# Two small attentions inside a fused kernel: order of transposes, products and softmax sums on TensorE, three filler matmuls, and the place of one GpSimd add

**Profile.** The page is one execution under the profiler, slowest core; times in us unless marked ns, Lnnn a source line. Parts: engine busy times, 40 slices in busy tenths (PEclk is TensorE's granted clock), DMA queues, the critical chain, the costliest instruction groups (busy, mean ns, idle before and its releaser), DMA issues.

```text
span 142.7 us, 2322 instructions
## 1 busy us (share of the span) xinstructions
PE 121.1 (85%) x899; PEld 81.7 (57%) x905; DVE 76.9 (54%) x209; ACT 47.8 (34%) x116; POOL 17.1 (12%) x39
## 2 busy tenths in 40 slices
PE   5799999997869697799899999876998878975953
PEld 1647578694269354455499998522435544534552
DVE  1708548968990413712470000449455789746991
ACT  4227449863100131811520000168878211024001
POOL 1295295031000000010000000060000000000000
PEclk9999999985687999789999999999999999997799
DMA  4996000389999900000000000000000000000001
GB/s 127 337 388 262 0 0 5 83 197 185 186 179 177 171 8 0 0 0 0 0 5 0 0 5 0 0 0 0 0 5 0 5 2 0 0 5 0 0 0 37
DMA packets 11383, 8.44 MB, mean 59 GB/s; under 512 B 1133, under 2 KB 10605, under 8 KB 11373
## 3 DMA queue, kind: packets, MB, share of 16 engines
q1 hardware_dynamic: 11085, 8.08, 25.4%
q10 hardware_dynamic: 288, 0.22, 0.5%
HBM read 3.97 MB, written 0.13 MB: 29 GB/s over the span
## 4 chain that ended last, share of the span: by engine, by line
PE 66%; DVE 19%; ACT 8%; issue 3%; DMA 2%; ACTq 0%; DVEq 0%
PE ps L1186 12%; PE ps L1215 5%; PE ps L915 4%; PE ps L1094 4%; PE ps L980 3%; PE ps L1077 3%; PE ps L1292 3%; DMA w_sb<-in_w 2%; DVE big L821 2%; PE ps L1149 2%; PE ps L1017 2%; PE ps L1007 2%; PE ps L1351 2%; PE ps L1140 2%; PE ps L958 1%
## 5 line engine op out<-in xcount | busy, mean ns | idle before, releaser
L915 PE MATMUL ps<-ones_bf 128*128 128x512 bf16 x73 | 21.5, 437 | 2.0 <-POOL ones_bf L299 1.3
L1186 PE MATMUL ps<-u,big 128*128 128x256 f16 (+15 forms) x192 | 17.8, 253 | 0.6 <-ACT u L523 0.6
L1186 PEld LDWEIGHTS ps<-u,big 128*128 128x128 f16 x192 | 17.7, 196 | 0.8 <-issue 0.8
L915 PEld LDWEIGHTS ps<-ones_bf 128*128 128x128 bf16 x79 | 8.4, 112 | 10.1 <-issue 4.0
L821 DVE SCALAR_TENSOR_TENSOR big<-pT,ps 128x512 f32<-128x512 f32 x16 | 10.4, 684 | 5.9 <-ACT pT L537 5.9
L537 ACT ACTIVATE pT<-ps,wl 128x512 f32<-128x512 f32 x16 | 10.1, 690 | 1.1 <-PE ps L1256 0.7
L797 DVE TENSOR_TENSOR ys<-ps,segm 128x256 f32<-128x256 f32 x1 | 0.4, 425 | 13.8 <-PE ps L1186 13.8
L1094 PE MATMUL ps<-c_sb,wprod 128*128 128x128 f32 x36 | 5.9, 342 | 2.1 <-DVE wprod L742 2.1
L1215 PE MATMUL ps<-big,xa 128*66 128x512 f32 x16 | 7.5, 592 | 0.0
L1094 PEld LDWEIGHTS ps<-c_sb,wprod 128*128 128x128 f32 x36 | 5.7, 255 | 2.5 <-issue 2.5
L392 ACT ACTIVATE sq<-ps 128x256 f32<-128x256 f32 x1 | 0.4, 383 | 19.6 <-PE ps L949 19.6
(11 more groups left out here) (293 smaller groups left out, 221.7 us busy)
## 6 DMA issues: line engine op xcount, KB each, us to landing
big<-gtap SPq DMA_DIRECT2D x32, 128.0 KB, 3.8
w_sb<-in_w SPq DMA_DIRECT2D x1, 644.0 KB, 5.8
mstu_sb<-in_mstu SPq DMA_DIRECT2D x1, 512.0 KB, 3.9
c_sb<-in_c SPq DMA_DIRECT2D x1, 429.5 KB, 5.1
c_sb<-in_c SPq DMA_DIRECT2D x1, 384.0 KB, 5.9
c_sb<-in_c SPq DMA_DIRECT2D x1, 296.0 KB, 5.7
wmlp_sb<-in_wmlp SPq DMA_DIRECT2D x2, 128.0 KB, 5.5
dwbd_sb<-in_dwbd SPq DMA_DIRECT2D x1, 256.0 KB
```

The lines of the kernel that those rows point to most:

```text
L915: t.matmul(bank(free), ones_bf[:, 0:P], ones_bf[:, :], start=True, stop=True)
L1186: mm = t.matmul(yv[:, :, j:NA], ftap_j[:, tap_part, j, :], u4[:, u_part, :, 0:NA - j], start=(tap_part == u_part == j == 0), stop=(u_part ...
```

**Timings so far.**

| | before |
|---|---|
| time, median of 2 runs | 144.31 us (143.41 to 145.2) |
| profiled execution: time, span | 144.48 us, 142.7 us |
| busy PE, DVE, ACT, POOL | 121.1, 76.9, 47.8, 17.1 us |
| chain that ended last, shares | PE 66%, DVE 19%, ACT 8%, issue 3%, DMA 2% |
| filler matmuls (L915), all | 73, 21.5 us busy |
| granted TensorE clock, 7 to 30 us | 1.00 |
| granted TensorE clock, 30 to 34, 34 to 38, 42 to 50 us | 0.65, 0.50, 0.82 |
| granted TensorE clock, 56 to 60, 60 to 64, 64 to 70 us | 0.82, 0.76, 1.00 |

**Computes.**

```python
# first attention: 4 batches, 32 channels, N = 256 pixels
q = jnp.einsum('bcn,dc->bdn', xf, wq) + bq[None, :, None]
k = jnp.einsum('bcn,dc->bdn', xf, wk) + bk[None, :, None]
v = jnp.einsum('bcn,oc->bon', xf, wv) + bv[None, :, None]
scores = jnp.einsum('bdn,bdm->bnm', q, k) / scale
attn = jax.nn.softmax(scores, axis=2)
out = jnp.einsum('bcm,bnm->bcn', v, attn).reshape(B, C, H, W)
x = gamma[0] * out + x
...
# second attention, on tokens after a layer norm
scores = jnp.where(causal, jnp.einsum('bqd,bkd->bqk', q, k) / jnp.sqrt(jnp.float32(d)), -jnp.inf)
weights = jax.nn.softmax(scores.astype(jnp.float32), axis=-1)
out = jnp.einsum('bqk,bkd->bqd', weights, v)
```

**Change tried.**

- The three fillers ahead of the first attention's scores are gone.
- In both attentions the transposes of all four batches stand first in TensorE's queue. Then come the first products of batches 0, 1 and 2, the spread of the sums, their second products, and last the two products of batch 3.
- The sums are spread on TensorE straight from their column of `psum`, broadcast over 32 columns as the weights, with one matmul for each batch and half (8 instead of 2). The tile `rex` and GpSimd's two copies into it are gone.
- VectorE takes the reciprocal of the sums before it waits for the transposes of batch 3, not after.
- GpSimd's add on `w3_sb` (128x1024) stands later in its queue, and waits for `enh`, the convolution block's result.

```diff
@@ gpsimd
-            pool.wait_ge(s("prob0"), 1)
-            g.tensor_copy(rex[:, :, :, :], psum[:, :, :, None].broadcast_to([P, NH, B, C])).then_inc(s("rex"), 1)
...
-            pool.wait_ge(s("in_g"), landed["in_g"])
-            g.tensor_scalar(w3_sb[:, WQ:WE], w3_sb[:, WQ:WE], col[:, COL_ONE:COL_ONE + 1], None, ALU.add
-                            ).then_inc(s("w3"), 1)
...
-            pool.wait_ge(s("prob2"), 1)
-            pool.wait_ge(s("rex_ps"), NH)
-            g.tensor_copy(rex[:, :, :, :], psum[:, :, :, None].broadcast_to([P, NH, B, C])).then_inc(s("rex"), 1)
+            pool.wait_ge(s("in_g"), landed["in_g"])
+            pool.wait_ge(s("enh"), 1)
+            g.tensor_scalar(w3_sb[:, WQ:WE], w3_sb[:, WQ:WE], col[:, COL_ONE:COL_ONE + 1], None, ALU.add
+                            ).then_inc(s("w3"), 1)
@@ vector (the same with pT2_ps and prob2 in the second attention)
             for b in range(B):
-                dve.wait_ge(s("pT0_ps"), b + 1)
                 if b == 3:
                     dve.wait_ge(s("p0"), B)
                     v.reciprocal(psum[:, :, :], psum[:, :, :]).then_inc(s("prob0"), 1)
+                dve.wait_ge(s("pT0_ps"), b + 1)
@@ tensor
-            def spread_sums(nth, k):
-
-                pe.wait_ge(s("rex"), nth)
+            def spread_sums(k):
+
                 for h in range(NH):
-                    t.matmul(bank(k, 128 * h, 128 * h + 128), rex[:, h, :, :].rearrange("p b c -> p (b c)"), ident,
-                             start=(h == 0), stop=True, skip_group_check=True).then_inc(s("rex_ps"), 1)
+                    for b in range(B):
+                        mm = t.matmul(ps[32 * b:32 * b + 32, k, 128 * h:128 * h + 128],
+                                      psum[:, h, b:b + 1].broadcast_to([P, C]), ident, start=(h == 0), stop=True,
+                                      tile_position=(0, 32 * b), skip_group_check=True)
+                mm.then_inc(s("rex_ps"), 1)
...
-            keep_clock(3, 0)
...
+            def attend0(b, m):
+
+                return t.matmul(ps[32 * b:32 * b + 32, 6, 0:N], vtok[:, m, b, :], pT[:, b, m, :],
+                                start=(m == 0), stop=(m == 1), tile_position=(0, 32 * b), skip_group_check=True)
-            turn0(0)
-            turn0(1)
-            turn0(2)
-            attend0(0)
-            turn0(3)
-            attend0(1)
-            attend0(2)
-            spread_sums(1, 4)
-            attend0(3)
+            for b in range(B):
+                turn0(b)
+            pe.wait_ge(s("pT0"), 3)
+            for b in range(3):
+                attend0(b, 0)
+            pe.wait_ge(s("prob0"), 1)
+            spread_sums(4)
+            for b in range(3):
+                attend0(b, 1)
+            pe.wait_ge(s("pT0"), 4)
+            attend0(3, 0)
+            pe.wait_ge(s("pT0_b"), 1)
+            attend0(3, 1).then_inc(s("o0"), 1)
...
@@ the second attention: turn2, attend2 and spread_sums(5) in the same new order
```

More of the change, by code:

```diff
@@ L132, in build @@
         psum = sb("psum", [P, NH, B])
-        rex = sb("rex", [P, NH, B, C])
         rgt = sb("rgt", [P, N])
@@ L456, in _ @@
             a.activation(pT[:, 3, 1, :], bank(2, 0, N), ACT.Copy).then_inc(s("pT0_b"), 1)
-            act.wait_ge(s("rex_ps"), NH)
+            act.wait_ge(s("rex_ps"), 1)
             a.activation(rgt[:, :], bank(4, 0, N), ACT.Copy, scale=col[:, COL_GAMMA:COL_GAMMA + 1]).then_inc(s("rgt"), 1)
@@ L517, in _ @@
             a.activation(pT[:, 3, 1, 0:128], bank(2, 0, 128), ACT.Copy).then_inc(s("pT2_b"), 1)
-            act.wait_ge(s("rex_ps"), 2 * NH)
+            act.wait_ge(s("rex_ps"), 2)
             a.activation(rgt[:, :], bank(5, 0, N), ACT.Copy).then_inc(s("rgt"), 1)
@@ L765, in _ @@
             for b in range(B):
-                dve.wait_ge(s("pT2_ps"), b + 1)
                 if b == 3:
@@ L769, in _ @@
                     v.reciprocal(psum[:, :, :], psum[:, :, :]).then_inc(s("prob2"), 1)
+                dve.wait_ge(s("pT2_ps"), b + 1)
                 cols_b = 384 if b < 3 else N
@@ L1141, in turn2, with attend2 @@
                 mm.then_inc(s("pT2_ps"), 1)
[L1143 to L1163, removed]
+            def attend2(b, m):
+                return t.matmul(ps[32 * b:32 * b + 32, 6, 128 * m:N], vtok[:, m, b, :],
+                                pT[:, b, :, :].rearrange("p h n -> p (h n)")[:, 256 * m:256 + 128 * m],
+                                start=(m == 0), stop=(m == 1), tile_position=(0, 32 * b), skip_group_check=True)
+            for b in range(B):
+                turn2(b)
+            pe.wait_ge(s("pT2"), 3)
+            for b in range(3):
+                attend2(b, 0)
+            pe.wait_ge(s("prob2"), 1)
+            spread_sums(5)
+            for b in range(3):
+                attend2(b, 1)
+            pe.wait_ge(s("pT2"), 4)
+            attend2(3, 0)
+            pe.wait_ge(s("pT2_b"), 1)
+            attend2(3, 1).then_inc(s("o2"), 1)
             keep_clock(7, 0)
```

**Effect.** The edit saved 4.4% of the run time.

| | before | after |
|---|---|---|
| time, median of the runs of one comparison | 144.1 us (143.07 to 148.96, 10 runs) | 140.27 us (136.76 to 141.64, 11 runs) |
| ratio of times, 95% interval | | 0.9556 (0.9484 to 0.9627) |
| profiled execution: time, span | 144.48, 142.7 us | 139.17, 137.4 us |
| busy PE, DVE, ACT, POOL | 121.1, 76.9, 47.8, 17.1 us | 116.8, 76.2, 47.8, 16.3 us |
| last exponential to product with the sums, first and second attention | 4.61, 5.05 us | 3.12, 3.21 us |

The kernel became faster by 4.4%, which is 6.4 us of 144.1 (5.4 to 7.4 by the interval). The ratio leaves out runs over 1.5% above the fastest of their kernel, so it is lower than the quotient of the two medians, 0.973. The means of all these runs are 144.9 and 139.5 us, 5.4 us apart, and the two profiled executions, at mean granted clocks of 0.940 and 0.938, differ by 5.3 us.

The account below looks back on a forecast made before the run. The prediction took TensorE's queue to bound the kernel in both attentions. Savings of 1.1 (fillers), 1.2 (first attention) and 1.2 (second) sum to 3.5 us, from 144.3 to 140.8 us, between 139.2 and 142.8.

Parts of the forecast that it names:

- the fillers: Ahead of the first attention's scores: three fillers hold TensorE's chain for 1.28 us; removing them saves about 1.1 us.
- GpSimd's add: On the expert and head weights: it slows VectorE's copy by 0.8 us, nearly hidden behind ScalarE's tap copies; counted 0.
- the price of the sums and of the products' order around them: First attention: sums without GpSimd or a 128-column pass, plus batch 3's transposes no longer waiting, 0.2 us more at most.
- First attention: Three batches' products cost one slot, not two, about 1.0 us; earlier transposes and cheaper sums at most 0.2 more.
- Second attention: Same order; merging batch 0's products, 1.42 us at a low clock, saves 0.8 to 1.4 us; 1.2 taken.
- the merge: Second attention: batch 0's products run side by side with those of batches 1 and 2, saving 0.8 to 1.4 us.
- The feared case: TensorE's clock stays at half speed through one attention and the weighted gather; kernel ends at 145.0 us; no separate chance.

**Why the prediction under-sized the gain.**

The forecast was a saving of 3.5 us, from 144.3 to 140.8, in a range from 139.2 to 142.8: 1.1 for the fillers, 1.2 for each attention, nothing for GpSimd's add. The direction was right. The runs gave a ratio of 0.9556 (0.9484 to 0.9627), a saving of 6.4 us of 144.1, which makes 137.7 us and lies below the range; the median, 140.27, lies in it, and the two profiles differ by 5.3 us. The main cause of the 5.3 us is the new work order of TensorE in the two attentions: from the start of the last exponential to VectorE's product of the output with the reciprocal sums it took 4.61 and 5.05 us before and 3.12 and 3.21 after, 3.3 us in all. The earlier first scores gave 1.4 us. The remaining 0.5 us came from stretches that the change doesn't touch. Of the 1.8 us by which the two profiles exceed the forecast, about 0.3 lie in the first attention, 0.6 in the second, 0.3 ahead of the first scores and 0.5 in those other stretches.

- **The step that failed is the price of the sums and of the products' order around them.** The forecast allowed at most 0.2 us in the first attention for everything but the merged products, and named no such term in the second. From the first product behind batch 3's transposes to the product with the sums it took 2.72 us before and 1.79 after in the first attention, and 2.34 and 1.73 in the second: 0.93 and 0.61 us. With the sums alone put back to GpSimd and two full-width matmuls, all else new, the second attention took 0.54 us longer at a like clock (0.75 and 0.73), and the first 1.08 us longer. Of the 1.08 us, 0.36 passed in slower transposes ahead of the products; from the first product to the end of the last it was 2.40 instead of 1.68 us, at most 0.7 for the sums, as a part of it ran at half clock. With the products queued batch by batch instead of alternating around the sums the attentions took 0.35 and 0.49 us longer, the second at a lower clock (0.69). As 128-column matmuls the sums stood alone between products, 0.64 us; as 32-column matmuls they run among the products. The Trainium skill says on its page "TensorEngine Tiling (Array Packing)", under Tiling Modes, that tiles of the array load weights and multiply in parallel, and that a change of the tiling mode drains the engine. The traces agree with the first: the sums' instructions start among the products (14.79 us beside 14.66) in the new form. Of a drain they show only that the full-width sums start at 16.12 us, where the products ahead of them, 0.82 us from 15.36, end. VectorE's earlier reciprocal was not tried alone.
- **First attention, forecast 1.2, measured 1.49 us: near by luck.** The forecast put 1.0 us on the products of three batches running side by side in one slot. As a mechanism that is right: when the old kernel had nothing but batch 3's transposes moved ahead, its three batches' products, queued batch by batch, took 1.08 us together, where the old order spent 0.98 on batch 0 and 0.99 on batches 1 and 2. As a size it is wrong: the first product behind batch 3's transposes came 1.89 us after the start of the last exponential before and 1.33 after, 0.56 us and not 1.0. About 0.3 us of batch 0's slot had filled time in which batch 3's transposes couldn't start anyway; only 0.65 us lay in their way (they started 1.30 us after the start of the last exponential before, 0.65 after). With these transposes put back behind batch 0's products, all else new, the stretch was 3.67 us instead of 3.12, 0.55 more at full clock. So a term too large by 0.4 and one too small by 0.7 nearly cancelled. With the transposes alone moved ahead in the old kernel the stretch shrank only from 4.61 to 4.43 us, because they ran at half speed in that trace and gave 0.45 us back.
- **Second attention, forecast 1.2, measured 1.84 us.** Here the merge was sized well: the first product behind batch 3's transposes came 2.71 us after the start of the last exponential before and 1.48 after, 1.23 us. What was missing is the 0.61 us behind it. The forecast saw that this stretch had run slowly, at a clock of 0.76, and feared that it would stay low. It did, at 0.73, but less work was left to run in it. How much of the 1.84 us the order gives depends on the clock: in the trace where the old order ran at full clock the stretch took 3.90 us, so the new order, 3.21 at 0.73, is 0.7 us better than the best that was seen of the old one. With batch 3's transposes put back behind batch 0's products it took 4.19 us, 0.98 more, and these products ran at half speed.
- **The three put-backs are no sum.** The transposes' place, the products' order and the sums' form add up to 0.55 + 0.35 + 1.08 = 1.98 us in the first attention, where the change gave 1.49: each trace has its own clock, and a part of the time is shared. All of this is read from one trace for each form; the times of the put-backs (ratios to before 0.9639, 0.9641 and 0.9719) have intervals that overlap the new kernel's.
- **Fillers, forecast 1.1, measured 1.39 us between the two profiles.** Of that 0.19 us is an earlier first matmul (4.44 for 4.63 us), and 1.2 the fillers. With the fillers alone taken out the kernel ran at a ratio of 0.9952 (0.9865 to 1.0039), 0.7 us of 144.8 and not clear of nothing. A likely reason is in two traces that kept the fillers, one with only GpSimd's add moved and one with only batch 3's transposes moved: there TensorE rose to full speed under them, the scores took 1.15 us instead of 2.09, and the first row maximum came at 9.41 and 9.66 us, against 9.45 to 9.84 in five traces without fillers. So the fillers cost 1.1 to 1.2 us in one draw of the clock and about nothing in others. TensorE came up early in two of three traces with fillers and in none of five without, so it stays open whether the fillers sometimes pay for themselves. The forecast took one trace for all.
- **GpSimd's add, forecast 0, measured 0.** With it alone moved, VectorE's first shifted copy fell from 1.07 to 0.29 us, the time from the product with the sums to the second half of the neighbour transposes stayed 6.10 us, and the ratio was 1.007 (0.9986 to 1.0155). The Trainium skill's page "SBUF — State Buffer" (Who interferes with whom) has VectorE and GpSimd take one shared port pair by an exclusive lock. The trace of before agrees: the long copy ended at 23.38 us, just behind the add's end at 23.24.
- **Clock where nothing was changed, forecast 0, measured -0.5 us.** The norm matmuls took 5.77 instead of 4.66 us (clock 0.70 for 0.88), the gather 4.87 instead of 6.49 (1.00 for 0.74). The feared case, in which the clock stays low through an attention and the gather, didn't come. The gather took 4.87 us in the three traces that have both the new sums and no fillers, and in one of five others. An earlier arrival doesn't explain that: the gather began at 38.19 us in a trace where it took 6.27, and at 39.63 in one where it took 4.87. Whether the change helps it stays open. The part of the 6.4 us beyond the 5.3 of the profiles stays open too, and some of it may be the draw of the runs: the means of all runs differ by 5.4 us, and the ten runs of the old kernel beside the new one stayed above 143.0 us, while nineteen others of the same kernel went down to 140.92.

**What to carry to other kernels.**

When small products go to column groups of TensorE, put everything that stands among them into column groups as well: in this kernel two full-width matmuls among them cost 0.54 us where the clock was alike. Queue the work that the other engines wait for (here the last batch's transposes, 0.55 us) ahead of work that can pile up and then run side by side. Before a filler or a slow stretch is priced by one trace, look at what the clock did there, since another execution may have it otherwise.

**What the runs showed of the hardware that was not expected.**

- The moment at which TensorE comes up to full speed at the start differs between executions of nearly the same program. The same 16 score instructions took 2.09 us in six traces and 1.15 us in two. The two fast ones had the three fillers ahead of the scores, and so had one of the slow ones, the profile before, whose program is the same up to there. The profile's granted clock reads 1.00 in both cases, so here the half speed of 1.2 GHz is to be read from the duration of an instruction. The Trainium skill's page "TensorE: Matmul & The Clock Gate" (Part 1) tells of such a difference from run to run; the traces agree.
- Products of three batches with 128 rows and 32 columns each took 1.08 us when queued batch by batch, against 1.05 for one batch alone: TensorE overlapped them without any alternation in the program. Alternation still gave 0.35 us in the first attention; why it did was not tested.
- One stretch of the same instructions, from the last exponential of the second attention to the product with the sums, changed by more than 1 us with the clock: in the old order it took 3.90 us at a granted clock of 1.00, 4.77 at 0.82 and 5.05 at 0.76.
